# Cross-attention and expert layer: small per-tile steps moved from VectorE to GpSimd, gates fetched by gather, output projection split into rounded halves

## The diff under test

It does seven things.

1. Three small operations of each tile, the variances of the query norm, of the output norm and of x1 (`q_var`, `o_var`, `x1_var`), leave VectorE; GpSimd does them as `tensor_scalar`, each right before the power that uses it. `x_eps`, eight operations of 128x2, moves likewise.
2. From the fourth tile on (`PLAIN = 3`) the output projection takes 12 float32r matmuls in place of 4 float32 matmuls. ScalarE writes the rounded `oT_hi` in place of `oT`; VectorE makes `oT_lo` for each tile, and `wo_hi` and `wo_lo` are made once.
3. The gates are no longer split in three bf16 parts and listed: they are stored as rows in DRAM and fetched with 16 indirect DMAs of GpSimd. A list has 4 columns, not 10, and the second list of expert 0 is gone.
4. The lists run four experts ahead, not two: those of experts 0 to 3 are ahead of the first expert. The one-hot matrix of expert 0 is made in two halves.
5. The first expert's tokens are transposed and split in halves of 128 rows, each when its own gather has landed.
6. `keep_busy` puts 10 matmuls without a use (128x512, bf16) on TensorE between the lists and the first expert.
7. Bias and gate of the result are one VectorE operation on the matmul's output; ScalarE prepares bias times gate ahead.

```diff
+    PLAIN = 3
-        CONSTS = 12
+        CONSTS = 13
+        AHEAD = 4
 # TensorE
             def o_turn(t, p, r):
                 pe.wait_ge(s_os, t + 1)
                 at_least(pe, s_oTs, t)
+                at_least(pe, s_oTl, t - PLAIN)
...
+                if t < PLAIN:
+                    for c in range(C):
+                        mm = pe.matmul(W[:, 0:H], oT[:, c * P:(c + 1) * P], wo[:, c, :],
+                                       start=(c == 0), stop=(c == C - 1))
+                    mm.then_inc(s_w, 1)
+                    return
+                if t == PLAIN:
+                    pe.wait_ge(s_wol, 1)
                 for c in range(C):
-                    mm = pe.matmul(W[:, 0:H], oT[:, c * P:(c + 1) * P], wo[:, c, :],
-                                   start=(c == 0), stop=(c == C - 1))
+                    col = slice(c * P, (c + 1) * P)
+                    pe.matmul(W[:, 0:H], oT_hi[:, col], wo_lo[:, c, :], start=(c == 0), stop=False)
+                    pe.matmul(W[:, 0:H], oT_hi[:, col], wo_hi[:, c, :], start=False, stop=False)
+                pe.wait_ge(s_oTl, t - PLAIN + 1)
+                for c in range(C):
+                    mm = pe.matmul(W[:, 0:H], oT_lo[:, c * P:(c + 1) * P], wo_hi[:, c, :], start=False, stop=(c == C - 1))
...
+            def keep_busy(n):
+                for _ in range(n):
+                    pe.matmul(bank[4][:, :], identb, constb[:].rearrange("q a n -> q (a n)"), start=True, stop=True)
...
-            first_lists()
-            xe_turn(0, 0, 0)
-            lists(0, 0, 0)
-            lists(1, 1, 0)
+            lists(0, 0)
+            keep_busy(3)
+            for e in range(1, AHEAD):
+                lists(e, e % 2)
+            keep_busy(2)
+            first_turn(0)
+            keep_busy(2)
+            first_turn(1)
+            keep_busy(3)
             for e in range(E - 1):
                 p, r = e % 2, e // 2
                 first(e, p, r)
-                if e + 2 < E:
-                    lists(e + 2, p, r + 1)
+                if e + AHEAD < E:
+                    lists(e + AHEAD, p)
 # VectorE
+            def o_low(t, p, r):
+                if t < PLAIN:
+                    return
+                dve.wait_ge(s_oTs, t + 1)
+                at_least(dve, s_w, t)
+                dve.tensor_tensor(oT_lo[:], TO[:, :], oT_hi[:].bitcast(F32), ALU.subtract).then_inc(s_oTl, 1)
+
+            def wo_low():
+                dve.wait_ge(s_woh, 1)
+                dve.tensor_tensor(wo_lo, wo[:], wo_hi.bitcast(F32), ALU.subtract).then_inc(s_wol, 1)
...
-            steps(NT, [(5, residual), (6, take_logits), (5, x1_stats), (0, q_var), (5, x1_aggr), (3, q_rec), (4, o_var),
-                       (3, o_scale), (1, q_max), (3, o_mean), (5, x1_var), (0, q_norm), (1, q_sub)],
-                  {1: centre_output, 4: lambda: x_stats(5), 6: lambda: x_stats(6), 8: lambda: x_stats(7), NT: lay_table})
+            steps(NT, [(5, residual), (6, take_logits), (5, x1_stats), (4, o_low), (5, x1_aggr), (3, q_rec),
+                       (3, o_scale), (1, q_max), (3, o_mean), (0, q_norm), (1, q_sub)],
+                  {1: centre_output, 3: wo_low, 4: lambda: x_stats(5), 6: lambda: x_stats(6), 8: lambda: x_stats(7), NT: lay_table})
...
-            def add_bias(s, e, p, r):
+            def weigh(s, e, p, r):
                 dve.wait_ge(s_y, CS * e + s + 1)
...
-                dve.tensor_tensor(yb[:, p, s, :], Y[s][:, 0:H], b2[:, e, :], ALU.add).then_inc(s_yb, 1)
+                dve.scalar_tensor_tensor(out=ys[:, p, s, :], in0=Y[s][:, 0:H], scalar=ge[:, e, s, e:e + 1],
+                                         in1=b2g[:, p, s, :], op0=ALU.mult, op1=ALU.add).then_inc(s_ys, 1)
 # ScalarE
-                act.activation(oT[:], TO[:, :], ACT.Copy).then_inc(s_oTs, 1)
+                act.activation(oT if t < PLAIN else oT_hi[:], TO[:, :], ACT.Copy).then_inc(s_oTs, 1)
+
+            def wo_high():
+                act.wait_ge(s_prep, PREP_DONE)
+                act.activation(wo_hi, wo[:], ACT.Copy).then_inc(s_woh, 1)
 # GpSimd
+            def x_eps(b):
+                pool.wait_ge(s_xaggr, 2 * b + 2)
+                pool.tensor_scalar(epsx[:, 2 * b:2 * b + 2, :], mvx[:, 2 * b:2 * b + 2, 1:2], EPS, EPS, ALU.add, ALU.mult)\
+                    .then_inc(s_eps, 1)
+
             def q_root(t, p, r):
+                pool.wait_ge(s_sq, t + 1)
+                pool.wait_ge(s_eps, r + 1)
+                pool.tensor_scalar(varq[:, p, :], sumsq[:, p, :], 1.0 / INNER, epsx[:, t, :], ALU.mult, ALU.add)\
+                    .then_inc(s_var, 1)
                 pool.wait_ge(s_var, t + 1)
                 pool.tensor_tensor(rq[:, p, :], varq[:, p, :], mhalf[:, 0:1], ALU.pow).then_inc(s_rq, 1)
...
             def o_root(t, p, r):
+                pool.wait_ge(s_osq, t + 1)
+                pool.tensor_scalar(varo[:, p, :], osq[:, p, :], 1.0 / INNER, EPS, ALU.mult, ALU.add).then_inc(s_ovar, 1)
                 pool.wait_ge(s_ovar, t + 1)
...
             def x1_root(t, p, r):
-                pool.wait_ge(s_x1stat, 3 * (t + 1))
+                pool.wait_ge(s_x1stat, 2 * (t + 1))
+                pool.tensor_scalar(var1[:, p, :], mv1[:, p, 1:2], 1.0 + EPS, EPS * EPS, ALU.mult, ALU.add)\
+                    .then_inc(s_x1var, 1)
+                pool.wait_ge(s_x1var, t + 1)
...
+            def gather_gates(e):
+                if e == 0:
+                    pool.wait_ge(s_gate_rows, 16)
+                for s in range(CS):
+                    pool.indirect_dma_start(
+                        ge[:, e, s, :], None, gate_dram,
+                        bass.IndirectOffsetOnAxis(ap=idx[:, e, s:s + 1].bitcast(U32), axis=0)).then_inc(s_ge[e], 16)
```

More of the change, by code:

```diff
@@ L51, in wait_apart, with xattn_experts @@
         eng.sem_inc(passes)
-def xattn_experts(nc, a, out, xn_dram):
+def xattn_experts(nc, a, out, xn_dram, gate_dram):
     NB, NX, H = 8, 256, 256
@@ L144, in xattn_experts @@
         grec = sb("grec", [P, NT])
-        gres = sb("gres", [P, ET])
+        gate_rows = sb("gates", [P, NT, E])
         slotcol = sb("slotcol", [P, P, NT], BF16)
-        late_half = sb("late_half", [P, P])
         column = sb("column", [P, P], BF16)
[L149 to L152, removed]
+        entry = sb("entry", [P, ET, 4], BF16)
+        ge = sb("ge", [P, E, CS, E])
         idx = sb("idx", [P, E, CS], I32)
@@ L163, in xattn_experts @@
         wq_hi, wq_lo = w1_hi[:, 0, :, INNER:2 * INNER], w1_lo[:, 0, :, INNER:2 * INNER]
+        wo_hi, wo_lo = (w[:, 1, 0, :].rearrange("q (c h) -> q c h", c=C) for w in (w1_hi, w1_lo))
         xT_hi, xT_lo = (w[:].rearrange("q a f h -> q (a f h)").rearrange("q (b k n) -> q b k n", b=NB, k=KH)
@@ L209, in xattn_experts @@
         os_ = sba("os", [P, 2, INNER])
-        oT = sba("oT", [P, INNER])
+        oT = wk[:, 1, :]
+        oT_hi = sba("oT_hi", [P, INNER], F32R)
+        oT_lo = sba("oT_lo", [P, INNER], F32R)
         x1T = sba("x1T", [P, H])
@@ L218, in xattn_experts @@
         hm_lo = sb("hm_lo", [P, FC, CAP], F32R)
-        yb = sb("yb", [P, 2, CS, H])
+        b2g = sb("b2g", [P, 2, CS, H])
         ys = sb("ys", [P, 2, CS, H])
@@ L285, in xattn_experts @@
         s_oTs = sem("s_oTs")
+        s_woh = sem("s_woh")
+        s_wol = sem("s_wol")
+        s_oTl = sem("s_oTl")
         s_w = sem("s_w")
@@ L289, in xattn_experts @@
         s_x1stat = sem("s_x1stat")
+        s_x1var = sem("s_x1var")
         s_r1 = sem("s_r1")
@@ L307, in xattn_experts @@
         s_sel = sem("s_sel")
+        s_oh_half = sem("s_oh_half")
         s_oh = sem("s_oh")
@@ L310, in xattn_experts @@
         s_il = sem("s_il")
-        s_first = sem("s_first")
-        s_taken = sem("s_taken")
         s_idx = sem("s_idx")
-        s_ge = sem("s_ge")
+        s_gates = sem("s_gates")
+        s_gate_rows = sem("s_gate_rows")
+        s_ge = [sem(f"s_ge{e}") for e in range(E)]
+        s_xe_first = [sem(f"s_xe_first{h}") for h in range(2)]
+        s_xeT_first = sem("s_xeT_first")
+        s_xeh_first = sem("s_xeh_first")
         s_xe = sem2("s_xe")
@@ L331, in xattn_experts @@
         s_y = sem("s_y")
-        s_yb = sem("s_yb")
+        s_b2g = sem("s_b2g")
         s_ys = sem("s_ys")
@@ L369, in xattn_experts, with list_bank @@
         SEL_RANKS = 2
+        SEL_SLOT = 5
+        SEL_COLUMN = 6
+        XE_FIRST = bank[1], bank[6]
+        def list_bank(e):
+            return bank[7] if e in (1, 3) else bank[0]
         def bit_counted(k):
@@ L443, in _ @@
             sp.wait_ge(s_kv, NB)
-            for e in range(1, E):
+            for e in range(1, 4):
                 w_load(e)
+            sp.wait_ge(s_gates, 1)
+            sp.dma_start(gate_dram.rearrange("(t q) e -> q t e", q=P), gate_rows[:]).then_inc(s_gate_rows, 16)
+            for e in range(4, E):
+                w_load(e)
+            for p in range(2):
+                sp.wait_ge(s_sc[p], 32 * (E // 2))
         @block.tensor
@@ L618, in _, with lists @@
```

(193 more changed lines are left out.)

38 lines of the change are left out of this document (2 added, 36 removed).

## The computation

```python
def attention(x, context):                      # x (8,256,256), context (8,120,256), after a layer norm of x
    q = layer_norm(x @ Wq, ln_q_g, ln_q_b)      # inner width 512 = 8 heads x 64
    k, v = split(context @ Wkv)                 # a null key and value are put in front of both
    q = softmax(q, axis=-1) * 8.0
    k = softmax(k, axis=tokens)
    out = q @ (k^T v)                           # per head
    return layer_norm(out, ln_out_g, ln_out_b) @ Wout

x = x + attention(layer_norm(x), context)

def experts(x):                                 # 2048 tokens, 8 experts, each takes its best 256 tokens
    xn = layer_norm(x)
    xn = xn * rsqrt(mean(xn * xn) + EPS) * norm_weight   # RMS norm of what the outer layer norm gives
    probs = softmax(xn @ router_w.T + router_b)
    gates, idx = top_k(probs.T, 256)
    h = gelu(xn[idx] @ fc1_w.T + fc1_b)         # 256 -> 1024
    ye = h @ fc2_w.T + fc2_b                    # 1024 -> 256
    out = zeros.at[idx].add(ye * gates)
    return out / max(zeros.at[idx].add(gates), 1e-9)

x = x + experts(x)
```

## Baseline

| | us |
|---|---|
| median of 3 runs | 300.38 (300.23 to 302.01) |
| the profiled execution's own time | 299.81 |
| its span in the trace | 297.7 |

### Profiler output for the unedited kernel

How to read it: one execution, slowest core, us unless ns; L and a number is a source line. 1 busy time by engine, 2 the same in 40 slices (tenths; PEclk the granted TensorE clock), 3 DMA queues, 4 the chain that set the end, 5 groups by cost and what they waited for, 6 DMA issues and landing times.

```text
span 297.7 us, 5599 instructions
## 1 busy us (share of the span) xinstructions
PE 250.9 (84%) x1858; PEld 228.5 (77%) x1858; DVE 214.9 (72%) x671; ACT 182.4 (61%) x460; POOL 155.9 (52%) x164
## 2 busy tenths in 40 slices
PE   7999998789999999999411215999999999999980
PEld 3689887668889889998310115999999999999970
DVE  1486996899998987896477785256877979777430
ACT  1737776336456456566477502667889888789630
POOL 5430630978878878753489721334454443442422
PEclk9999999999999999999955555899999999999997
DMA  7899100006311211121386430113758576613113
GB/s 223 287 336 380 70 0 0 0 2 215 122 55 40 70 35 43 64 73 62 100 310 234 153 140 28 35 39 35 262 111 305 141 228 200 172 39 35 18 20 35
DMA packets 17104, 35.12 MB, mean 118 GB/s; under 512 B 2866, under 2 KB 12466, under 8 KB 14900
## 3 DMA queue, kind: packets, MB, share of 16 engines
q1 hardware_dynamic: 14004, 30.57, 29.6%
q0 software_dynamic: 3072, 4.20, 8.5%
HBM read 28.46 MB, written 6.29 MB: 117 GB/s over the span
## 4 chain that ended last, share of the span: by engine, by line
PE 71%; DVE 15%; issue 3%; ACT 2%; DMA 2%; POOL 2%; SPq 1%; DVEq 0%; POOLq 0%; ACTq 0%
PE bank L575 9%; PE bank L689 5%; PE bank L691 5%; PE bank L690 5%; PE attended L558 5%; PE bank L672 4%; PE bank L673 4%; PE bank L674 4%; DVE hits L954 3%; PE bank L566 2%; PE bank L626 2%; PE bank L549 2%; PE bank L540 2%; PE bank L542 2%; PE bank L541 2%
## 5 line engine op out<-in xcount | busy, mean ns | idle before, releaser
L1396 POOL DMA_INDIRECT out_dram<-ys,idx x16 | 27.8, 1736 | 38.1 <-ACT ys L1284 35.9
L1071 DVE TENSOR_TENSOR hm_lo<-hm,hm_hi 128x512 fp32r<-128x512 f32 x32 | 22.0, 691 | 25.2 <-ACT hm_hi L1275 23.5
L1384 POOL DMA_INDIRECT xe<-xn_rows,idx x16 | 18.7, 1166 | 38.0 <-PE attended L654 15.6
L689 PE MATMUL bank<-w_lo,hm_hi 128*128 128x256 f32 x128 | 37.5, 293 | 0.5 <-DVE hm_lo L1071 0.5
L691 PE MATMUL bank<-w_hi,hm_lo 128*128 128x256 f32 x128 | 36.2, 283 | 0.0
L690 PE MATMUL bank<-w_hi,hm_hi 128*128 128x256 f32 x128 | 36.2, 283 | 0.0
L1193 ACT ACTIVATE qT<-bank 128x512 f32<-128x512 f32 x16 | 9.6, 597 | 34.6 <-PE bank L549 34.6
L575 PE MATMUL bank<-wo,oT 128*128 128x256 f32 x128 | 30.3, 380 | 0.0
L672 PE MATMUL bank<-xeT_lo,w_hi 128*128 128x256 f32 x96 | 27.4, 285 | 0.0
L673 PE MATMUL bank<-xeT_hi,w_hi 128*128 128x256 f32 x96 | 27.3, 284 | 0.0
L674 PE MATMUL bank<-xeT_hi,w_lo 128*128 128x256 f32 x96 | 27.3, 284 | 0.0
(11 more groups left out here) (211 smaller groups left out, 816.2 us busy)
## 6 DMA issues: line engine op xcount, KB each, us to landing
w<-in_w1T_dram SPq DMA_DIRECT2D x4, 1024.0 KB, 4.9
w<-in_w2T_dram SPq DMA_DIRECT2D x4, 1024.0 KB, 6.3
w_odd<-in_w1T_dram SPq DMA_DIRECT2D x4, 1024.0 KB, 5.3
w_odd<-in_w2T_dram SPq DMA_DIRECT2D x4, 1024.0 KB, 5.2
w<-in_xT_dram SPq DMA_DIRECT2D x4, 512.0 KB, 9.1
xs<-in_x_dram SPq DMA_DIRECT2D x4, 512.0 KB, 10.2
out_dram<-x SPq DMA_DIRECT2D x16, 128.0 KB, 1.7
xn_rows<-xn SPq DMA_DIRECT2D x16, 128.0 KB, 1.7
```

Source lines behind the costliest of these rows:

```text
L689: pe.matmul(Y[s][:, 0:H], hm_hi[:, f, col], w2_lo[:, p, f, :], start=(f == 0), stop=False)
L1071: dve.tensor_tensor(hm_lo[:, 2 * g:2 * g + 2, :], hm[:, 2 * g:2 * g + 2, :], hm_hi[:, 2 * g:2 * g + 2, :].bitcast(F32), ALU.subtract).then ...
L1396: pool.indirect_dma_start(out_rows, bass.IndirectOffsetOnAxis(ap=idx[:, e, s:s + 1].bitcast(U32), axis=0), ys[:, p, s, :], None, compute_o ...
```

## Expected

GpSimd was to become the limit in the tiles, adding 11 us (9 to 11 more, 3 more filling, 2 less at the end). With minus 7 behind the tiles, plus 4 gave 304.5 us, 80% between 295 and 311.

## On the chip

Change in run time: -2.5%.

The changed kernel takes 293.30 us (median of 4 runs, 293.28 to 293.43) against 300.47 us: a ratio of 0.9752, 95% interval 0.9719 to 0.9784, 2.5% faster. The profiled execution has a span of 291.5 us.

A forecast was written before the change was run, and what follows sets the result against it.

The forecast's parts named there:

- What limits the tiles: Tiles: GpSimd replaces TensorE as the limit, about 54 us of work against 44.5 us for eight tiles.
- The price of the moved operations: Tiles, GpSimd: three more 128x1 operations at 0.55 to 0.69 us each plus gaps, about 2.0 us per tile.
- the 3 us of filling: Start of the tiles: 3 us more while the pipeline fills, where the halves of the weights are made too.
- the 2 us given back in the last tiles: Last tiles: 2 us less, because they have no query work.
- way to the other side: Tiles: GpSimd's small operations overlap waits or cost under 0.4 us, TensorE stays limit: 291 us; faster by over 1% given 0.28.
- The projection: Tiles, TensorE: twelve passes take 1.38 us instead of 1.73 us in float32, about 0.35 us less per tile.
- VectorE: Tiles: VectorE loses three small operations and gains one of 128x512, about even.
- Behind the tiles: After the tiles: the change gains, together minus 7 us.
- an earlier first expert matmul: Behind the tiles: half gathers, a shorter VectorE chain and no second list ahead start it 3 us earlier.
- the clock: First expert: extra matmuls raise TensorE's clock of 0.50 earlier, worth 1.5 us.
- two lists: Experts, where TensorE limits: two lists of 1.00 us each leave, 2 us less.
- the last result: End of the kernel: the last result saves one ScalarE operation, 0.5 us.

## Afterwards

### Why the prediction was wrong

The prediction was 304.5 us (295 to 311), slower by over 1% most likely. The kernel took 293.3 us.

**What limits the tiles: right.** It said that GpSimd, at 82% of a steady stretch before, would become the limit with three more operations of 128x1 per tile. It did: in the chain of the changed kernel whole steps run on GpSimd alone, 5.81 us from one addition of the query bias to the next. With the three operations done twice the kernel took 300.86 us, about 8 us more by the ratios to the kernel before; without GpSimd's eight additions of a 128x512 bias row (a part of the computation left out) it took 289.18 us, about 4 us less, and TensorE limited again at 5.24 us a tile.

**The price of the moved operations: wrong, and the step that failed.** It took a `tensor_scalar` of 128x1 on GpSimd for 0.55 to 0.69 us, from two other rows of GpSimd: the power (0.548 us) and a `tensor_scalar` that makes the negated mean (0.694 us). With the gaps this made 2.0 us per step, 54 us of GpSimd's work in a stretch of 44.5, and plus 11 us for the tiles. (Its 6.5 us for a tile that carries a bias row is an average over eight tiles, of which only six carry one; beside the price this slip is small.) The moved operations took 0.19 to 0.26 us each, 0.64 us together, and GpSimd's busy time in the stretch rose from 36.33 to 39.97 us, not to 54. Neither row was a price for them:
- The power itself is what costs 0.55 us. Its median on 128x1 is 0.548 to 0.550 us in the kernel before, in the changed one and in those with the operations doubled or put back.
- The negated mean held a wait. In the kernel before it started at 94.85 us, while VectorE ran a 128x512 addition with both operands in SBUF from 94.70 to 95.38, and ended at 95.51; its median was 0.661 us. In the kernel with the variances done twice it started at 101.52 us, when that addition (100.94 to 101.62) had nearly ended, and took 0.26 us; there its median was 0.262 us. The two pairs (start, us):
```profile
94.70 0.68 DVE L856 TENSOR_TENSOR zq<-zq,nqmax 128x512 f32<-128x512 f32 x1
94.85 0.66 POOL L1354 TENSOR_SCALAR nm<-mv,r 128x1 f32<-128x1 f32 x1
...
100.94 0.68 DVE L889 TENSOR_TENSOR zq<-zq,nqmax 128x512 f32<-128x512 f32 x1
101.52 0.26 POOL L1415 TENSOR_SCALAR nm<-mv,r 128x1 f32<-128x1 f32 x1
```
  All 16 of the kernel before fit this: the eleven beside that addition took 0.66 to 0.80 us, the five without it 0.26 to 0.27. In the changed kernel, where it mostly starts 0.3 us into the addition, it took 0.49. The same coincidence shows on VectorE: the query variance, 128x1, was recorded at 0.87 us from 97.13 us beside a GpSimd addition that ended at about 98.0, and at 0.14 us at the least. The Trainium skill, "SBUF — State Buffer", section "SBUF: two separate sides", says that VectorE and GpSimd share a pair of SBUF ports as an exclusive lock, which a VectorE operation with two SBUF inputs contends for; these rows agree with it. A moved operation waited once too: one of the 16 output variances of the changed kernel took 1.04 us, from 66.67 to 67.71, beside a long VectorE subtraction that ended at 67.66; the others took 0.19.

So the tiles were not 11 us slower. From the first value matmuls to the first search operation they took 140.94 us against 141.17, and the whole kernel with only its tile stage put back as before took 294.02 us, the changed kernel's time within the interval. By parts, up to the fourth tile's projection they took 75.50 us against 75.29, from there to the eleventh's 38.10 against 38.88, and from there on 27.34 against 27.00. So neither the 3 us of filling nor the 2 us given back in the last tiles came either. The forecast's way to the other side, GpSimd's small operations at less than 0.4 us each and 291 us in total, was the nearest to what happened, but for its clause that TensorE's saving would come through.

**The projection: right in size, but it did not come through.** It said 0.35 us less TensorE time per tile; where TensorE limits, a tile took 5.24 us in place of 5.56. In the changed kernel five of the seven tiles behind the fourth did run at that pace, but two took 5.81 and 6.10 us, where GpSimd's work had come late: 5.44 us on average, and the tiles ahead of these and behind them gave back most of what that gained. With a float32 projection for all tiles and the variances on GpSimd the kernel took 293.18 us, the same: TensorE then limited at 5.56 us a tile, while GpSimd's steps, as in the changed kernel, took 5.53 us on average. That the two are nearly equal, so that the tiles came out even, is chance. With the variances on VectorE the split is worth 2.3 us (294.02 against 291.72 us).

**VectorE: hardly a limit.** It said that VectorE would come out about even; its busy time in the stretch went from 40.01 to 38.50 us. With the variances left on VectorE and the split projection, it was busy for 44.28 of 44.5 us and held up one tile of that stretch, by 0.6 us, and the kernel took 291.72 us, the best of the runs that compute everything, about 1.8 us less than the change by the ratios (their intervals touch) and 1.6 us less in the tiles of the traces. So moving the variances is, as far as this shows, a small loss here, not a gain.

**Behind the tiles: right in the sum, and this is the main cause of the measured outcome.** The kernel is faster because of what changed behind the tiles: with that alone it took 294.02 us, against 300.87 for the kernel before, measured beside it. It said minus 7 us: 3 for an earlier first expert matmul, 1.5 for the clock, 2 for two lists, 0.5 for the last result. The clock and the lists came as forecast; that the sum did is partly luck, as the first term was 1.3 us too large and the last 0.8 us too small. First the chain in the kernel before (start, us, what), then the busy times between 172 and 179 us, before and after (length, TensorE, its weight loads, VectorE, ScalarE, GpSimd, each with its instructions; then the granted clock, DMA share and GB/s):
```profile
184.04 1.13 PE bank L626 x16
...
188.36 0.21 PE bank L674
188.57 0.16 PE bank L672
188.73 0.12 PE bank L673
...
172.00:179.00 7.00, 1.15 (x16) 1.07 (x16) 6.02 (x19) 0.00 (x0) 2.34 (x2) 0.50 0.35 138
...
172.00:179.00 7.00, 4.80 (x53) 3.69 (x55) 6.67 (x16) 0.00 (x0) 2.69 (x2) 0.50 0.40 152
```
The traces show
- 1.69 us for the first expert matmul, counted from the first search operation, not 3. A second pass of list matmuls (1.13 us) is gone from ahead of it, but the extra matmuls stand in TensorE's way too: without them the first expert matmul came at 183.48 us, not 183.90, with the search starting at the same time (149.10 and 149.14).
- 1.40 us for the clock. Before, the first expert's matmuls came every 0.21 us until about 188.5 us, at a granted clock of 0.50 (1.2 GHz), after TensorE had been busy for 1.15 of 7 us between 172 and 179 us; after, TensorE was busy for 4.80 of these 7 us, and nearly all expert matmuls came every 0.12 us. With the extra matmuls alone taken away the kernel took 294.72 us, 1.4 us more, and the first 15 expert matmuls came at the lower clock again.
- 2.2 us for the two lists. In the kernel before an expert with a list on TensorE takes 13.04 us (192.56 to 205.60), one without 11.94 (260.31 to 272.25).
- 1.32 us at the end: 0.49 up to the last scatter's start, and 0.83 behind it. The diff also moves the last two waits from GpSimd's queue to SyncE's; whether that is the cause of the 0.83 wasn't tried.

Together minus 6.6 us in the traces, and 6.9 us in the kernel that has these parts alone. The parts were not built one by one, but for the extra matmuls.

### What to carry to other kernels

A row of a small operation on GpSimd or VectorE is not a price: look at its minimum and median, and at what the other of the two was doing, before you multiply it; a different operation of the same shape (here the power) is no stand-in. An engine at 82% with gaps between dependent operations has little room: here it limited at 90% busy, and what was saved on the engine that limited before then bought nothing. Before moving work off an engine because it looks full, try the saving alone: here the split projection paid about 2 us (2.3 by the medians, 1.8 in the traces) with VectorE at 99.5% and nothing after VectorE had been relieved at GpSimd's expense.

### What the runs showed that was not expected

VectorE had more room than its busy share said. The kernel with the variances left on VectorE and the split projection added 13 operations of 0.68 us to it, and the tiles still became faster. Over seven steady tiles VectorE sat idle for 4.44 of 38.88 us in the kernel before, mostly in front of the addition to the residual, and for 0.15 of 37.28 us in this one; its busy time rose by 2.7 us where 4.7 us of work came in. The rest is not the query variance: that operation of 128x1, recorded at 0.14 us at the least and 1.25 us at the most before, was as long in both (medians 0.60 and 0.61 us). Records of neighbouring operations overlap by some hundredths of a us (one ended at 94.78 us, the next had started at 94.70), which is part of it; the split was not pursued.

Doubling three GpSimd operations of 0.19 to 0.27 us made the tiles 7.5 us longer, 7.5 / 16 = 0.47 us a tile, of 0.26 + 0.19 + 0.19 = 0.64 us of work added to each.
